# Wave attention with row-tiled scores: two GpSimd products per element, two PSUM banks, unrolled

**Profile.** One profiled execution on the slowest core, in us unless ns is written; L12 is line 12 of the kernel. 1 busy time (PEld: TensorE's weight loads), 2 busy tenths in 40 slices (PEclk: granted clock), 3 DMA queues, 4 the chain that ended last, 5 costly groups with the idle time before them and its releaser, 6 DMA issues.

```text
span 1087.9 us, 17648 instructions
## 1 busy us (share of the span) xinstructions
PE 785.8 (72%) x6301; PEld 515.9 (47%) x6301; DVE 635.9 (58%) x1752; ACT 323.9 (30%) x741; POOL 265.6 (24%) x373
## 2 busy tenths in 40 slices
PE   5542592656766530299438988999999897977997
PEld 3332480223334420177325655666666565654664
DVE  4563014885756665033267967777677566976444
ACT  3100240882601500122122521222223891521121
POOL 1013115671075001300423600000000671810000
PEclk9665695886999855599867989999999898988999
DMA  9120231000000030221100011111110000000110
GB/s 366 51 77 25 81 96 32 2 2 1 1 0 1 0 117 10 77 89 64 44 9 1 3 39 36 36 36 38 41 36 30 2 4 1 3 2 15 38 36 27
DMA packets 26905, 42.62 MB, mean 39 GB/s; under 512 B 3666, under 2 KB 21972, under 8 KB 26068
## 3 DMA queue, kind: packets, MB, share of 16 engines
q1 hardware_dynamic: 24788, 37.50, 10.6%
q0 software_dynamic: 2048, 4.20, 1.3%
HBM read 34.35 MB, written 7.34 MB: 38 GB/s over the span
## 4 chain that ended last, share of the span: by engine, by line
PE 55%; DVE 16%; POOL 11%; issue 6%; DVEq 5%; ACT 3%; DMA 3%; ACTq 0%; SPq 0%; POOLq 0%
PE ps L290 50%; POOL sent L785 3%; POOL et L791 3%; PE ps L276 2%; DVE big L1539 2%; POOL big L1597 2%; DVE stats L252 2%; PE ps L1259 1%; POOL work L1098 1%; DVEq L1536 1%; POOL big L1085 1%; DVEq L1546 1%; DVE e L1921 1%; POOL work L1600 1%; DMA v<-sent 1%
## 5 line engine op out<-in xcount | busy, mean ns | idle before, releaser
L290 PE MATMUL ps<-xnt,slots 128*128 128x512 f32 x424 | 203.2, 605 | 0.4 <-DVE k L2149 0.2
L290 PEld LDWEIGHTS ps<-slots,big 128*128 128x128 f32 (+1 forms) x1168 | 150.7, 191 | 57.2 <-issue 39.6
L290 PE MATMUL ps<-slots,big 128*128 128x128 f32 (+1 forms) x1168 | 154.4, 279 | 7.2 <-DVE big L2043 4.1
L270 POOL TENSOR_TENSOR rstd<-variance,minus_half 128x4 f32<-128x4 f32 x30 | 30.7, 1023 | 368.6 <-DVE variance L257 368.6
L290 PEld LDWEIGHTS ps<-xnt,slots 128*128 128x128 f32 x424 | 74.6, 195 | 58.3 <-issue 56.4
L276 PE MATMUL ps<-cfs,xn 128*128 128x128 f32 x104 | 29.3, 429 | 97.1 <-DVE xn L262 97.0
L1856 ACT ACTIVATE work<-ps 128x512 f32<-128x512 f32 x72 | 43.0, 597 | 146.8 <-PE ps L290 146.8
L954 DVE SCALAR_TENSOR_TENSOR x<-ps,gcol,x 128x128 f32<-128x128 f32 x288 | 81.1, 344 | 6.6
L290 PE MATMUL ps<-big,work 64*128 64x256 f32 (+2 forms) x256 | 64.2, 515 | 21.4 <-POOL work L1600 12.2
L2043 DVE TENSOR_TENSOR big<-work,ps 128x512 f32<-128x512 f32 x72 | 49.5, 688 | 45.9 <-ACT work L1856 45.6
L276 PEld LDWEIGHTS ps<-cfs,xn 128*128 128x128 f32 x104 | 17.6, 173 | 108.2 <-DVE xn L262 102.6
(11 more groups left out here) (320 smaller groups left out, 1443.6 us busy)
## 6 DMA issues: line engine op xcount, KB each, us to landing
slots<-in_l2f SPq DMA_DIRECT2D x36, 192.0 KB, 2.4
slots<-in_l1f SPq DMA_DIRECT2D x8, 768.0 KB, 4.5
slots<-in_l0f SPq DMA_DIRECT2D x8, 514.0 KB, 3.8
slots<-in_l3f SPq DMA_DIRECT2D x17, 192.0 KB, 2.4
v<-sent SPq DMA_DIRECT2D x8, 256.0 KB, 3.7
made<-e SPq DMA_DIRECT2D x16, 128.0 KB, 1.9
sent<-slots SPq DMA_DIRECT2D x1, 1280.0 KB
cfs<-in_cf SPq DMA_DIRECT2D x1, 1173.5 KB, 7.9
```

What stands on the lines that cost most here:

```text
L270: pool.tensor_tensor(rstd[:, 4 * h:4 * h + 4], variance[:, 4 * h:4 * h + 4], minus_half[:, 4 * h:4 * h + 4], ALU.pow).then_inc(rstd_ready, 1)
L290: return pe.matmul(o, lhs, rhs, start=start, stop=stop)
```

**Timings so far.**

| what | value |
|---|---|
| median of 3 runs | 1088.11 us (1087.16 to 1089.39) |
| profiled execution, its own time | 1089.71 us |
| span of its trace | 1087.9 us |
| granted TensorE clock, mean of the span | 0.846 of full speed |
| TensorE busy in the span | 785.8 us (72%) |
| VectorE busy in the span | 635.9 us (58%) |
| GpSimd busy in the span | 265.6 us (24%) |
| 305 to 343.3 us: TensorE, VectorE, GpSimd busy | 25.90, 20.36, 34.50 us of 38.30 |

**Computes.**

```python
def proj(Wm, bm):
    return (xn @ Wm + bm).reshape(B, T, H, W).transpose(0, 2, 1, 3)
q_f, k_f = (proj(Wqf, bqf), proj(Wkf, bkf))
q_p, k_p = (proj(Wqp, bqp), proj(Wkp, bkp))
v = (xn @ Wv + bv).reshape(B, T, H, Dh).transpose(0, 2, 1, 3)
q_norm = _l2norm(jnp.sin(q_f * t_pos + q_p))
k_norm = _l2norm(jnp.sin(k_f * t_pos + k_p))
inter = jnp.einsum('bhtw,bhsw->bhts', q_norm, k_norm) * iscale
inter = inter * causal
attn = inter / num_attended
out = jnp.einsum('bhts,bhsd->bhtd', attn, v)
out = out.transpose(0, 2, 1, 3).reshape(B, T, C) @ Wo + bo
```

**Change tried.**

`moving` and `still` now hold both halves with two masked copies each, so that each product of GpSimd covers both halves in one operation of 256 columns. The mask `wave_pair` selects a pair of heads within each 64 partitions. The scores are four matrix products of 64 rows and 128 columns, in place of two of 128 rows and 256 columns; the two row halves go to two PSUM banks, so an element has two banks with 256 columns each. VectorE's product with the table reads both banks; the weighted sum picks its columns in the new order, and starts its four column groups for one half after the other. All 16 elements are unrolled on all engines.

```diff
@@ -53,7 +53,7 @@
     c["head_mod_four"] = np.broadcast_to(np.arange(H)[None, None, :] % 4 == np.arange(4)[None, :, None], (128, 4, H)).reshape(128, 64)
     c["four_ones"] = np.broadcast_to(np.arange(32)[None, None, :] // HD == np.arange(4)[None, :, None], (128, 4, 32)).reshape(128, 128)
     c["head_of_four"] = (p[:, None] // HD % 4 == np.arange(4)[None, :])
-    c["wave_pair"] = (p[:, None] // (2 * W) == np.arange(4)[None, :])
+    c["wave_pair"] = (p[:, None] // (2 * W) % 2 == np.arange(2)[None, :])
     c["wave_parity"] = (p[:, None] // W % 2 == np.arange(2)[None, :])
 
     half = np.arange(2)[None, :, None]
@@ -1591,18 +1591,17 @@
             st = 4
             pool.wait_ge(wv_unit, 8)
 
-            def step(b, s):
-                waitfrom(pool, ha_score, base("score", st), b - 1)
-                for hf in range(2):
-                    pool.tensor_tensor(moving[:, s, 256 * hf:256 * hf + 256].rearrange("p (i t) -> p i t", t=L),
-                                       seq(waves[:, hf, :], b, L).unsqueeze(1).to_broadcast([128, 4, L]),
-                                       cst("wave_pair").unsqueeze(2).to_broadcast([128, 4, L]), ALU.mult)
-                    last = pool.tensor_tensor(still[:, s, 128 * hf:128 * hf + 128].rearrange("p (j t) -> p j t", t=L),
-                                       seq(waves[:, 2 + hf, :], b, L).unsqueeze(1).to_broadcast([128, 2, L]),
-                                       cst("wave_parity").unsqueeze(2).to_broadcast([128, 2, L]),
-                                       ALU.mult)
-                last.then_inc(ha_in, 1)
-            rounds(pool, step, 0)
+            for b in range(B):
+                s = b % 2
+                if b >= 2:
+                    pool.wait_ge(ha_score, base("score", st) + b - 1)
+                pool.tensor_tensor(moving[:, s, 0:256].rearrange("p (f i t) -> p f i t", f=2, t=L),
+                                   waves[:, 0:2, L * b:L * b + L].unsqueeze(2).to_broadcast([128, 2, 2, L]),
+                                   cst("wave_pair").unsqueeze(1).unsqueeze(3).to_broadcast([128, 2, 2, L]), ALU.mult)
+                pool.tensor_tensor(still[:, s, 0:256].rearrange("p (f j t) -> p f j t", f=2, t=L),
+                                   waves[:, 2:4, L * b:L * b + L].unsqueeze(2).to_broadcast([128, 2, 2, L]),
+                                   cst("wave_parity").unsqueeze(1).unsqueeze(3).to_broadcast([128, 2, 2, L]),
+                                   ALU.mult).then_inc(ha_in, 1)
 
         def pe_wave(pe, stage, m):
             st = 4
@@ -1639,26 +1638,37 @@
                        workc[:, 0, 0:512]).then_inc(wv_spread, 1)
             pe.wait_ge(wv_unit, 8)
 
-            def step(b, s):
-                if has(b, 0):
-                    pe.wait_ge(ha_in, base("in", st) + b + 1)
-                    waitfrom(pe, ha_less, base("less", st), b - 1)
-                    for hf in range(2):
-                        last = mm(pe, bank(s)[:, 256 * hf:256 * hf + 256], still[:, s, 128 * hf:128 * hf + 128],
-                                  moving[:, s, 256 * hf:256 * hf + 256])
-                    last.then_inc(ha_score, 1)
-                if has(b, 2):
+            def scores(b):
+                s = b % 2
+                pe.wait_ge(ha_in, base("in", st) + b + 1)
+                if b >= 2:
                     pe.wait_ge(ha_less, base("less", st) + b - 1)
-                    pe.wait_ge(ha_val, base("val", st) + b - 1)
-                    waitfrom(pe, ha_at, base("at", st), b - 3)
+                for hf in range(2):
+                    for r in range(2):
+                        last = mm(pe, bank(2 * s + r)[:, 128 * hf:128 * hf + 128],
+                                  still[64 * r:64 * r + 64, s, 128 * hf:128 * hf + 128],
+                                  moving[64 * r:64 * r + 64, s, 128 * hf:128 * hf + 128])
+                last.then_inc(ha_score, 1)
+
+            def weighted(b):
+                s = b % 2
+                pe.wait_ge(ha_less, base("less", st) + b + 1)
+                pe.wait_ge(ha_val, base("val", st) + b + 1)
+                if b >= 2:
+                    pe.wait_ge(ha_at, base("at", st) + b - 1)
+                for c in range(2):
                     for g in range(4):
-                        for c in range(2):
-                            i = 2 * g + c
-                            last = mm(pe, bank(4 + s)[32 * g:32 * g + 32, 0:64],
-                                      values[:, s, 128 * c + 32 * g:128 * c + 32 * g + 32],
-                                      exps_t[:, s, 64 * i:64 * i + 64], start=(c == 0), stop=(c == 1))
-                    last.then_inc(ha_av, 1)
-            rounds(pe, step, 2)
+                        i = 4 * (g % 2) + 2 * (g // 2) + c
+                        last = mm(pe, bank(4 + s)[32 * g:32 * g + 32, 0:64],
+                                  values[:, s, 128 * c + 32 * g:128 * c + 32 * g + 32],
+                                  exps_t[:, s, 64 * i:64 * i + 64], start=(c == 0), stop=(c == 1))
+                last.then_inc(ha_av, 1)
+
+            for b in range(B + 2):
+                if b < B:
+                    scores(b)
+                if b >= 2:
+                    weighted(b - 2)
             pe_out_heads(pe, st, "l1a_wo", 2)
             pe_turn(pe, m + 1, xn)
             for c in range(4):
@@ -1700,10 +1710,9 @@
             act.wait_ge(wv_sum, 1)
             act.sqrt(workc[:, 0, 0:512], bank(4)).then_inc(wv_norm, 1)
 
-            def step(b, s):
+            for b in range(B):
                 act.wait_ge(ha_av, base("av", st) + b + 1)
-                act.copy(seq(at, b, L), bank(4 + s)[:, 0:64]).then_inc(ha_at, 1)
-            rounds(act, step, 0)
+                act.copy(at[:, L * b:L * b + L], bank(4 + b % 2)[:, 0:64]).then_inc(ha_at, 1)
             act_turn(act, m + 1, bias("l1a_g2"), bias("l1a_be2"))
             act.wait_ge(wf_bias, 1)
             for c in range(4):
@@ -1770,13 +1779,16 @@
                               row("l1a_iscale").unsqueeze(2).unsqueeze(1).to_broadcast([128, B, H, HD]), ALU.mult)
             dve.drain()
 
-            def step(b, s):
-                waitfrom(dve, ha_av, base("av", st), b - 1)
+            for b in range(B):
+                s = b % 2
+                if b >= 2:
+                    dve.wait_ge(ha_av, base("av", st) + b - 1)
                 make_values(dve, b, s, "value_wave")
                 dve.wait_ge(ha_score, base("score", st) + b + 1)
-                dve.tensor_tensor(exps_t[:, s, 0:512].rearrange("p (i t) -> p i t", t=L), banks(s, 1, L),
-                                  cst("wave_causal").unsqueeze(1).to_broadcast([128, 8, L]), ALU.mult).then_inc(ha_less, 1)
-            rounds(dve, step, 0)
+                dve.tensor_tensor(exps_t[:, s, 0:512].rearrange("p (r i t) -> p r i t", r=2, t=L),
+                                  ps[:, 2 * s:2 * s + 2, 0:256].rearrange("p r (i t) -> p r i t", t=L),
+                                  cst("wave_causal").unsqueeze(1).unsqueeze(1).to_broadcast([128, 2, 4, L]),
+                                  ALU.mult).then_inc(ha_less, 1)
             for h in range(2):
                 dve.wait_ge(ha_out, base("at", st, 2) + h + 1)
                 dve.tensor_tensor(xi[:, 4 * h:4 * h + 4, :], xi[:, 4 * h:4 * h + 4, :], banks(2 + h, 1, 128), ALU.add)
```

**Forecast.** It took GpSimd's mask products to bound the wave attention, with no engine alone in front afterwards: 16 x (2.04 - 1.5) = 8.6 us, so 1088.1 - 8.6 = 1079.5 us, 8 times in 10 within 1075.5 to 1084.

**After the run.** The edit saved 1.2% of the run time.

The changed kernel takes 1075.2 us (median of 4 runs, 1073.41 to 1077.77) against 1087.76 us before (4 runs): 12.6 us less, ratio 0.9884 with a 95% interval of 0.9861 to 0.9907, so 10.1 to 15.1 us.

What follows compares the result with a forecast made beforehand.

Steps and rivals of the forecast that it cites:

- GpSimd ends last and is busy without a break: Wave attention before the change: GpSimd's two lines hold 58.7% of the chain of waits, one element every 2.04 us.
- span of 1.2 to 1.5 us for GpSimd: Wave attention: GpSimd's need per element with two products of 256 columns, 0.61 us alone, 0.80 us beside VectorE's values product.
- 64-row scores take about 0.70 us: TensorE in wave attention: four products of 64 rows and 128 columns take about the 0.70 us seen in a later stage.
- I take 1.5 us for the new period: no engine is alone in front any more: Wave attention: time per element falls from 2.04 to 1.5 us, with the other engines close behind GpSimd.
- ring: Wave attention, two elements: VectorE's operations 0.48 and 0.68, scores 0.70, weighted sum 0.45, signalling 0.6; 2.9 us, 1.45 us per element.
- the 0.6 us for signalling: Estimated signalling among VectorE's operations, scores and weighted sum over two elements of the wave attention.
- the 8.6 us forecast: Saving in wave attention: 16 x (2.04 - 1.5) us, all on the chain, as the output projection waits for the last element.
- Unrolling removes register work worth nothing more that I can count: Wave attention loops: unrolling all elements adds no countable saving to the 8.6 us.
- The new products with two broadcast dimensions could cost 0.45 us more each: Strongest contrary case, GpSimd's four-dimensional products: period 2.5 us, time 1095 us; chance of a slower kernel 0.05.

**Why the time fell more than forecast.**

The main cause: GpSimd's stream of mask products sets the period of the wave attention, before and after, and the change cut it from four products with 768 columns per element to two with 512. Two products of 128 columns, 0.35 us each, are gone from every element. The period fell from 2.04 to 1.33 us and the stage, measured from GpSimd's first product to the output projection, from 37.95 to 26.91 us: 11.0 of the 12.6 us. With GpSimd's four products put back alone, and all else of the change kept, the stage took 38.09 us and the kernel 1087.46 us (1087.29 us for the kernel before, run beside it). Below, VectorE's values product is the one that makes the masked values, and its table product the one that multiplies the scores with the table.

The prediction, point by point:

- "GpSimd ends last and is busy without a break": right. Before the change a product of 256 columns and one of 128 follow each other at 0.93 us, two such pairs make 1.86 us, and VectorE's values product adds 0.18 us. After it, two products of 256 columns make 1.14 us and the same wait adds 0.19 us. The forecast's span of 1.2 to 1.5 us for GpSimd holds the measured 1.33 us. In the trace before, the products of 256, 128 and 256 columns start at 308.21, 308.79 and 309.14 us; the last row has the scores of 128 rows, for the next point:

```profile
308.79 0.40 POOL L1600 TENSOR_TENSOR work<-slots,cfs 128x128 f32<-128x128 f32 x1
309.14 0.61 POOL L1597 TENSOR_TENSOR big<-slots,cfs 128x256 f32<-128x256 f32 x1
...
335.80 1.13 PE L290 MATMUL ps<-big,work 128*128 128x256 f32 x4 [0.46 <-POOL work L1600]
```

- "64-row scores take about 0.70 us": right, 0.71 us at the full clock, against 1.13 us for the scores of 128 rows before. But by themselves they bring the stage no time, as the 38.09 us with GpSimd's four products show; they are what allows the smaller masks.
- "I take 1.5 us for the new period: no engine is alone in front any more", worked out from a ring over VectorE's two products, the scores and the weighted sum: this is the step that failed. Its size was wrong, because the 0.6 us for signalling was an estimate that no row had measured: in the trace after, the waits between the four operations come to 0.21 us (0.14 us from table product to scores, 0.07 us from weighted sum to values product). With 0.21 us the forecast's own sum is 2.5 us, 1.26 us per element, less than GpSimd's 1.33 us. The whole ring takes 2.66 us for two elements (values product at 316.07, the next but one at 318.73) against the 2.9 us forecast, although the values product, with its wait for GpSimd, took 0.69 us of it and not 0.48. And it does not bind: with a third pair of banks for the scores, which opens the ring, the period stayed at 1.33 us. What sets it is GpSimd's stream, as the paragraph behind this list shows. The 1.5 us in place of 1.33 us are worth 16 x 0.17 = 2.7 us (0.8 us of them from rounding 1.45 up to 1.5), which covers the gap of 2.4 us between the 8.6 us forecast and the stage's 11.0 us.
- "Unrolling removes register work worth nothing more that I can count": right for this stage. With the loops unrolled and nothing else changed it took 37.86 us. In the time of that kernel there were 2.2 us less (interval 0.7 to 3.5), outside the stage.
- "The new products with two broadcast dimensions could cost 0.45 us more each": they cost nothing more, 0.61 us alone as the old ones.

VectorE looked like the new bound in the profile after: no idle time, and 46.7% of the chain of waits. It was not: one of its instructions had become longer. Its values product reads two tensors from SBUF, as GpSimd's products do, and takes 0.42 us where GpSimd is quiet and 0.76 us beside it, so that VectorE's 1.33 us per element are 1.02 us by itself; one GpSimd product per element takes 0.79 in place of 0.61 us. With the values product left out from the third element on, the period fell to 1.14 us, GpSimd's own, and VectorE had gaps of 0.39 us. The Trainium skill ("SBUF — State Buffer", section "SBUF: two separate sides") says that a VectorE operation with two SBUF inputs and a GpSimd operation that reads SBUF lock each other out for a whole instruction. The trace agrees on who waits: the values product (two SBUF inputs) waits and makes wait, the table product (scores from PSUM) stays at 0.68 us beside GpSimd. It does not show a wait of a whole instruction on GpSimd's side, which loses 0.19 us per element to a product of 0.42 us. Where the values product started 0.01 us ahead of GpSimd's product (310.28 and 310.29 us in the trace after), it took its 0.42 us and GpSimd's product 0.88 us, 0.27 us more than the 0.61 us it takes alone.

The time came out 4.3 us below the forecast: 2.4 us are the stage, 0.3 us come from the kernel before, which measured 1087.76 us beside the new one and not 1088.1, and 1.6 us lie outside the stage.

What stays open are these 1.6 us: the medians differ by 12.6 us and the stage by 11.0 us. The forecast had put everything outside the stage at nothing; the rest lies within the interval of the comparison (10.1 to 15.1 us), and no run shows its source. Unrolling alone gave 2.2 us outside the stage, so it may be that. Against it stands that the kernel with GpSimd's four products, which is unrolled too, was not faster than before, though its output projection took 1.7 us longer. In the two profiled executions a later expert block, which the change does not touch, differs by 3.4 us (170.18 against 166.79 us between the starts of two norms): the same 6 us of it ran at a granted clock of 0.72 before (459.78 to 465.78 us) and at 1.00 after (446.69 to 452.69 us). In the four other kernels, all of them unrolled, the block took 166.87 to 167.38 us and ran at 1.00 there, 166.87 us with the unrolling alone. That fits the 2.2 us, but the kernel with the loops was profiled once, and a single execution does not tell whether its others are like that.

**What to carry to other kernels.**

Where one engine has no gap, price a change by that engine's own stream first: from the trace before, 2 products x 0.58 us plus the 0.18 us that the values product adds would have given 1.34 us, against the measured 1.33 us, while a ring summed with guessed signalling gave 1.45 us. An engine without idle time in the trace is not proved to be the bound: look whether one of its instructions is longer than elsewhere (0.76 us against 0.42 us), and take the other party away. When GpSimd prepares operands for TensorE, choosing a matrix tiling that needs fewer masked copies can pay on GpSimd even where TensorE's own gain (scores of 0.71 in place of 1.13 us) brings no time.

**What was not expected of the hardware.**

TensorE's granted clock moved within the short stage. In the kernel before it was 0.50 from 310.40 to 311.50 us, just after the first scores, and 1.00 again from 313.20 us. In the changed kernel it fell at the same place and came back some 6 us later (columns: stretch, its length, busy time and instructions of each engine, granted clock, DMA share, GB/s):

```profile
302.50:307.00 4.50, 0.72 (x8) 0.55 (x8) 3.06 (x3) 0.00 (x0) 4.47 (x5) 0.99 0.02 5
307.00:313.60 6.60, 6.43 (x80) 4.97 (x80) 3.62 (x7) 0.42 (x2) 5.84 (x10) 0.50 0.00 0
313.60:329.40 15.80, 12.45 (x300) 9.56 (x296) 14.96 (x24) 2.76 (x13) 12.98 (x20) 1.00 0.01 2
```

0.50 is 1.2 GHz and 1.00 is 2.4 GHz. Before the fall TensorE had waited 4.29 us for GpSimd's first operands. At 1.2 GHz the scores take 1.23 us and the weighted sum 0.65 us (0.71 and 0.43 us at 2.4 GHz), and the elements follow at 1.74 us: for these few elements TensorE is the bound and GpSimd waits for it, 0.28 to 0.29 us each before two of its products. By my estimate that costs 3 x (1.74 - 1.33) = 1.2 us.

With GpSimd's four products put back the clock stayed low for the whole stage, while the kernel that was only unrolled, at nearly the same period (2.04 us against 2.06 us), had it back at 1.00 from 312 us on. The same stretch, in the same columns, of the kernel with four products and 64-row scores:

```profile
309.00:338.00 29.00, 24.78 (x322) 18.44 (x320) 14.80 (x27) 2.55 (x12) 29.00 (x58) 0.50 0.01 1
```

And of the kernel before, only unrolled, with 128-row scores:

```profile
309.00:338.00 29.00, 22.40 (x267) 14.00 (x265) 16.74 (x27) 2.55 (x12) 28.77 (x57) 0.95 0.01 2
```

With the low clock the output projection right behind took 3.79 us in place of 2.05 us. Within the stage TensorE still waits for GpSimd, 0.26 us before the scores at 338.43 us, so that the low clock shows mainly behind it. Why the one came back to 2.4 GHz and the other did not was not tried.
